# Filler matmuls counted step by step, and a new order for the attention of the 64-row query tiles

## The edit

Narrow units turn their probabilities at phase 8 in place of 10 (the split tile and last units did so already). The output product of a narrow unit is issued as 6 and 2 pieces (18 and 6 matmuls) at phases 15 and 16, in place of 5 and 3 pieces (15 and 9 matmuls) at phases 15 and 20 (15 and 16 in the split tile). `copy_o` stays at phase 13. The number of filler matmuls of a step is now computed from the columns and the nanoseconds that its other matmuls are put at, between 0 and 4, in place of 4 or none; so the input-projection steps get 2 each, half-empty fold steps 1, some latent steps 1 to 3. ScalarE issues `copy_probs` after the state's copies of the step instead of ahead of them, and waits twice more at the end of the wide tile.

```diff
--- before.py
+++ after.py
@@ -59,20 +59,21 @@
 PHASES = {P: dict(project_rope=0, project_first=1, copy_q=1, rotate_first=1, scores_latent=3, scores_rope=3, row_max=3,
                   exponent=4, normalise=4, turn_probs=9, copy_probs=9, values=11, copy_o=11, output_first=14),
           HALF_P: dict(project_rope=1, project_first=1, project_last=2, copy_q=2, rotate_first=1, rotate_last=2,
-                       scores_latent=4, scores_rope=5, row_max=5, exponent=6, normalise=6, turn_probs=10,
-                       copy_probs=10, values=12, copy_o=13, output_first=15, output_last=20)}
-SPLIT_PHASES = dict(low_q=2, turn_probs=8, copy_probs=8, low_probs=9, output_last=16)
-OUTPUT_FIRST = {P: C, HALF_P: 5}
+                       scores_latent=4, scores_rope=5, row_max=5, exponent=6, normalise=6, turn_probs=8,
+                       copy_probs=8, values=12, copy_o=13, output_first=15, output_last=16)}
+SPLIT_PHASES = dict(low_q=2, low_probs=9)
+OUTPUT_FIRST = {P: C, HALF_P: 6}
 SPLIT = len(TILES) - 2
 SPLIT_UNIT = FIRST[SPLIT]
 SPLIT_KEYS = TILES[SPLIT][0]
 SPLIT_STEP = SPLIT_KEYS + HALF_P - 1
 AT_END = {P: {1: dict(turn_probs=7, copy_probs=7, values=9, copy_o=9, output_first=12)},
           HALF_P: {2: dict(output_first=17, output_last=18),
-                   1: dict(turn_probs=8, copy_probs=8, values=10, copy_o=10, output_first=14, output_last=15)}}
+                   1: dict(values=10, copy_o=10, output_first=14, output_last=15)}}
 SPLIT_AT_END = {2: dict(copy_o=12, output_first=14, output_last=15),
                 1: dict(values=14, copy_o=14, output_first=16, output_last=16)}
 WARM = 4
+FILL_CYCLES, FILL_NS, FILLER = 900, 650, (107, 2 * P)
 WARM_LATENTS = (8, 6)
 WARM_DRAIN = 8
 WARM_MIX = (4, 24, 8, 6)
@@ -848,16 +849,44 @@
                         project_rope(g)
 
 
-            busy = set(range(GI_STEP, GI_STEP + N_GI))
-            busy.update(FOLD_STEP + FOLD_PACE * head + k for head in range(NH) for k in range(3))
-            for at, parts in parts_at.items():
-                if any(name in ("project_rope", "project_first", "project_last", "scores_latent", "scores_rope",
-                                "turn_probs", "values", "output_first", "output_last") for name, _ in parts):
-                    busy.add(at)
-            for end, q in LATENTS.items():
-                phases = LATENT[TILES[q][1]]
-                busy.update(range(end + 1, end + phases["kv"][1] + 1))
-                busy.update(end + r for r in (*phases["sums"], phases["spread"]))
+            def fillers(t):
+
+                loads = []
+                if 0 <= t - GI_STEP < N_GI:
+                    loads.append((430, 460))
+                head, k = divmod(t - FOLD_STEP, FOLD_PACE)
+                if 0 <= head < NH:
+                    loads.append((720, 690) if k == 0 else (530, 460))
+                q, r, phases = latent_at(t)
+                if r is not None:
+                    groups = sum(r == at for at in (*phases["q"], *phases["kv"]))
+                    width = TILES[q][1]
+                    loads.append((groups * (420, 640)[width == P], groups * 12 * width))
+                    if r in (phases["keys"], *phases["sums"], phases["spread"]):
+                        loads.append((300, 200))
+                for name, g in parts_at.get(t, ()):
+                    q, _ = UNITS[g]
+                    width, end, chunks = TILES[q][1], sum(TILES[q]), len(key_chunks(q))
+                    column = 35 if width < P else 55
+                    atoms = OUTPUT_FIRST[width]
+                    if name in ("project_first", "project_last") or name == "project_rope" and rope_leads(g):
+                        loads.append((9 * column, 9 * width))
+                    elif name == "scores_latent":
+                        loads.append((5 * end // 4 + 30, 3 * end) if q >= SPLIT else (5 * end // 3 + 100, 9 * end // 5))
+                    elif name == "scores_rope":
+                        loads.append((5 * end // 3 + 150, 9 * end // 5 + width))
+                    elif name == "turn_probs":
+                        loads.append((117 * chunks, 64 * chunks))
+                    elif name == "values":
+                        loads.append((170 * chunks, 384 * chunks) if q >= SPLIT else (330 * chunks, 230 * chunks))
+                    elif name == "output_first":
+                        loads.append((3 * atoms * column, 3 * atoms * width))
+                    elif name == "output_last":
+                        loads.append((3 * (2 * C - atoms) * column, 3 * (2 * C - atoms) * width))
+                ns, cycles = (sum(load[i] for load in loads) for i in range(2))
+                if not loads:
+                    return WARM
+                return max(min((FILL_CYCLES - cycles + FILLER[1] - 1) // FILLER[1], (FILL_NS - ns) // FILLER[0]), 0)
 
             pe.wait_ge(cleared, 1)
             pe.wait_ge(filled, 2)
@@ -879,10 +908,10 @@
             pe.wait_ge(w_split[2], C)
             for t in range(T):
                 between(t)
-                if t not in busy:
+                if (count := fillers(t)) > 0:
                     if t > 0:
                         pe.wait_ge(turned, 4 * t)
-                    stay_warm(rz_bank[0:1, 2 * P:4 * P], w_high[:, 0, 0:2 * P], WARM)
+                    stay_warm(rz_bank[0:1, 2 * P:4 * P], w_high[:, 0, 0:2 * P], count)
                 step(t)
 
             last = len(TILES) - 1
@@ -1067,6 +1096,8 @@
 
             def output_high(g):
                 act.wait_ge(pv_mm, g + 1)
+                if g == FIRST[1] - 2:
+                    act.wait_ge(tr_mm, g + 2)
                 if g >= 2:
                     act.wait_ge(y_mm, g - 1)
                 act.activation(o_parts[:, g % 2, 0], o_out(g), ACT.Copy).then_inc(o_high, 1)
@@ -1076,6 +1107,8 @@
                 act.wait_ge(tr_mm, g + 1)
                 if g >= 2:
                     act.wait_ge(pv_mm, g - 1)
+                if g == FIRST[1] - 1:
+                    act.wait_ge(o_done, g)
                 whole = [k for k, rows in chunks if rows == P]
                 part = chunks[-1] if chunks[-1][1] < P else None
                 out = split_prob[:, g % 2, 0] if UNITS[g][0] >= SPLIT else prob_t[:, g % 2]
@@ -1127,8 +1160,6 @@
                 for name, g in sorted(parts_at.get(t, ()), key=lambda part: part[0] == "copy_o"):
                     if name == "copy_o":
                         output_high(g)
-                    elif name == "copy_probs":
-                        copy_probs(g)
                     elif name == "exponent":
                         exponent(g)
                     elif name == "copy_q":
@@ -1136,6 +1167,9 @@
 
             def after_state(t):
 
+                for name, g in parts_at.get(t, ()):
+                    if name == "copy_probs":
+                        copy_probs(g)
                 if 0 <= t - ABS_STEP < 2 * NPIECE and (t - ABS_STEP) % 2 == 0:
                     abs_sums((t - ABS_STEP) // 2)
                 if 0 <= t - LAT_W_STEP < 4 * C and (t - LAT_W_STEP) % 2 == 0:
```

## The program it belongs to

```python
# per sequence (4 of them), T = D = 512
def cell(h, x):                       # GRU, 512 dependent steps
    gi, gh = x @ W_ih + b_ih, h @ W_hh + b_hh
    r = sigmoid(i_r + h_r); z = sigmoid(i_z + h_z)
    n = tanh(i_n + r * h_n)
    return (1 - z) * n + z * h
hs = scan(cell, cond, x)
# causal attention with latent queries and keys, 16 heads, on the 512 states
q  = (rmsnorm(hs @ w_q_a) @ w_q_b)    # per head 128 + 64 (rotary)
kv = rmsnorm(c_kv) @ w_kv_b
x  = x + softmax(mask(q k^T * scale)) v @ w_out
# then mixing of 8 block sums, layer norm, and a feed-forward block with ternary weights
x  = x + ffn(layernorm(x + mix(x)))
```

## Baseline

| | before |
|---|---|
| median of three runs | 1518.23 us |
| the profiled execution | 1516.58 us, span 1514.8 us (core 2) |
| spans of the eight cores | 1499.9 to 1514.8 us |
| mean granted TensorE clock, by core | 0.970 (core 2) to 0.984 (core 4) |
| busy share of the span, core 2 | PE 95%, weight loads 73%, VectorE 78%, ScalarE 59% |
| line 743 (turned probabilities), 1300 to 1380 us | idle before it 7.4 us in 5 waits, ended by VectorE line 1406 |
| line 743, 600 to 1060 us | idle before it 0.4 us in one wait for each of three tiles |

### Profiler output for the unedited kernel

How to read it: one execution, slowest core, us unless ns; L and a number is a source line. 1 busy time by engine, 2 the same in 40 slices (tenths; PEclk the granted TensorE clock), 3 DMA queues, 4 the chain that set the end, 5 groups by cost and what they waited for, 6 DMA issues and landing times. The chain is left out here.

```text
span 1514.8 us, 94251 instructions; the slowest of 8 cores (1499.9 to 1514.8 us)
## 1 busy us (share of the span) xinstructions
PE 1444.6 (95%) x38365; PEld 1106.2 (73%) x38365; DVE 1186.9 (78%) x9175; ACT 891.6 (59%) x5752; POOL 33.6 (2%) x63
## 2 busy tenths in 40 slices
PE   5999999999999999999999999999999999999998
PEld 5777777777777777777777776777777776666677
DVE  3766778888888888888888988888888767776743
ACT  4676777766556555666556655665556555554322
POOL 0000010000000000000000000000000000000000
PEclk9988999999999999999999999999999989998989
DMA  6232334431100000011000100000000000000300
GB/s 181 80 83 72 119 98 128 129 95 48 35 25 15 25 25 25 25 30 31 26 25 25 36 25 20 30 26 25 25 25 28 8 4 4 4 4 29 143 2 15
DMA packets 34324, 68.16 MB, mean 45 GB/s; under 512 B 5216, under 2 KB 17760, under 8 KB 33504
## 3 DMA queue, kind: packets, MB, share of 16 engines
q1 hardware_dynamic: 30048, 49.53, 10.9%
q0 software_dynamic: 3840, 12.59, 2.8%
HBM read 55.29 MB, written 6.82 MB: 41 GB/s over the span
## 5 line engine op out<-in xcount | busy, mean ns | idle before, releaser
L1214 DVE STREAM_TRANSPOSE turn<-bank 128x64 f32<-128x64 f32 x2048 | 409.4, 233 | 175.8 <-PE bank L551 166.1
L560 PEld LDWEIGHTS pair<-h_parts,late 128*128 128x128 f16 x8192 | 433.9, 96 | 118.8 <-issue 112.1
L953 ACT ACTIVATE n_coef<-pre 128x2 f32<-128x2 f32 x1024 | 206.5, 206 | 468.3 <-DVE pre L1220 468.3
L560 PE MATMUL pair<-h_parts,late 128*128 128x2 f16 x8192 | 479.0, 165 | 0.0
L563 PE MATMUL pair<-h_parts,late 128*128 128x4 f16 x8192 | 472.4, 165 | 0.0
L563 PEld LDWEIGHTS pair<-h_parts,late 128*128 128x128 f16 x8192 | 439.4, 96 | 0.0
L543 PE MATMUL bank<-late,h_parts 128*2 128x256 f16 x8192 | 322.2, 276 | 30.2 <-DVE h_parts L1235 15.1
L551 PE MATMUL bank<-late,h_parts 128*2 128x256 f16 x8192 | 322.1, 278 | 0.1
L1220 DVE TENSOR_REDUCE pre<-turn 128x2 f32<-128x6 f32 x2048 | 269.4, 132 | 1.3
L543 PEld LDWEIGHTS bank<-late,h_parts 128*2 128x2 f16 x8192 | 127.6, 81 | 178.1 <-DVE h_parts L1235 109.7
L1235 DVE TENSOR_TENSOR_SCAN h_parts<-h_coef,pair 128x16 f16<-128x16 f32 x1024 | 191.9, 188 | 49.7 <-ACT pair L960 3.5
(11 more groups left out here) (225 smaller groups left out, 1505.0 us busy)
## 6 DMA issues: line engine op xcount, KB each, us to landing
raw<-in_ffn POOLq DMA_DIRECT2D x48, 256.0 KB, 3.0
raw<-in_ffn SPq DMA_DIRECT2D x48, 256.0 KB, 2.9
late<-tern_scratch SPq DMA_DIRECT2D x3, 2048.0 KB, 14.8
fold_in<-in_fold SPq DMA_DIRECT2D x16, 320.0 KB, 3.0
fold_in<-in_fold SPq DMA_DIRECT2D x16, 256.0 KB, 2.8
wqk_mem<-in_w_hh SPq DMA_DIRECT2D x4, 768.0 KB, 12.2
tern_scratch<-abs_out SPq DMA_DIRECT2D x24, 128.0 KB, 1.8
tern_scratch<-tern_piece SPq DMA_DIRECT2D x24, 128.0 KB, 1.8
```

The costliest lines, as they stand in the source:

```text
L560: pe.matmul(terms[:, 1:5:2], w_low[:, c, RZ + m * P:RZ + m * P + P], h_parts[:, c, 6:7].to_broadcast([P, 2]), start=(m % 2 == 0 and c == 0 ...
L953: act.activation(n_coef[:, chunks, 3], pre[:, 0, chunks], ACT.Tanh, scale=0.5 / UP).then_inc((r_and_s, s_rest)[half], 1)
L1214: dve.transpose(turn[:, i, HALF_CHUNKS[half], 1:33], rz_bank[:, i * P + half * HALF_P:i * P + half * HALF_P + HALF_P]).then_inc(turned, 1)
```

## On the chip

Slower: a run takes 3.6% more time than it did.

The changed kernel takes 1578.06 us (median of four runs, 1561.56 to 1635.93), before 1518.5 us (median of four). The ratio is 1.0364, 95% interval 1.0328 to 1.0400, so about +55 us: slower, as forecast. The other three runs of the changed kernel have a median of 1573.95 us, 2 us inside the upper end of the forecast range.

What follows compares the result with a forecast made beforehand. The prediction took the recurrence to bound the loop, with background work free while it fits the gap. Its terms summed as 1518 + 36 + 12 - 3 - 5 = 1558 us, range 1538 to 1576 us.

Steps and rivals of the forecast that it cites:

- 24 more units would get it: Narrow tiles: the split tile's wait on copy_o before the turned probabilities spreads to 6 units in each of 4 tiles.
- 36 us for them, 1.52 us each: New waits in 24 narrow units: 1.67 us each, less some 0.15 us for fewer transposes, +36 us in all.
- 12 us by a lower clock: Narrow units with the new waits: TensorE's idle lowers its clock, estimated at 0.5 us a unit, +12 us.
- 3 us gained in the step of scores: Step of scores and turned probabilities: loses 0.53 us of transposes, perhaps 0.2 us a unit beyond the gap in two tiles, -3 us.
- 5 us gained by the fillers of the input projection: Input-projection steps: fillers may lift the 0.80 clock of 100 to 150 us; with better filler spread elsewhere, -5 us.
- The other side: Narrow tiles: wait belongs to the split tile alone, fillers bring the loop's clock to 1.00; about 1500 us; faster given 0.04.
- the filler term: Input-projection steps: fillers may lift the clock, with better filler spread elsewhere, -5 us.
- the overrated relief: Step of scores and turned probabilities: fewer transposes, perhaps 0.2 us a unit beyond the gap in two tiles, -3 us.

## Afterwards

### Why the prediction came out as it did

The change made the kernel slower by 3.6% (1518.5 to about 1574 us). The main cause: in the narrow tiles (64 query rows, worked off in units that start every 6 steps) TensorE's transposes of the probabilities were moved from phase 10 to phase 8 of their unit, but the copy of the attention output of the unit before (`copy_o`), which has to free the shared PSUM bank, stayed at its phase 13, one step earlier. TensorE issues its background work ahead of the step and VectorE behind it, so one step of distance is none: TensorE stands still, with the next step of the recurrence behind it in its queue. The trace went from 10 such waits (11.7 us of idle) to 34 (45.2 us). With the old phases put back and all else kept the kernel took 1519.33 us (ratio 0.9997 to the kernel before, 0.9968 to 1.0025); with the copy moved one step earlier in place of that, it took 1506.06 us, 0.9% less than before.

The forecast was 1558 us, 1538 to 1576. Its steps, one by one:

- **The split tile (448 keys, the last narrow one in the loop) had this wait already, and 24 more units would get it.** Right, in mechanism and in count: 34 waits less 10.
- **36 us for them, 1.52 us each.** Nearly right. The turning step (the one that holds the transposes) grew by 1.36 us in the tiles of 192 and 256 keys (2.52 to 3.88) and by 1.46 in the others (2.52 to 3.98), 12 units each, 33.8 us. The 4.25 us that I priced it by, from one start of line 543 to the next, is typical of the split tile, but I set it against an ordinary step of another tile, 2.58 us, where the same step of the split tile takes 2.67 us without the wait.
- **12 us by a lower clock, as TensorE idles more.** The direction was right, the size was short. It was 13.5 us in these tiles on the median core. But the metric is the slowest of eight cores, and time at half clock in these tiles ran from 10 to 109 us by core, with the same waits on each. With ten filler matmuls put into each of the waits the clock of these tiles went from 0.92 back to 1.00 and the kernel took 1543.2 us, about 31 us less, 5 of them (median core) in the split tile, whose waits are old. The Trainium skill ("TensorE: Matmul & The Clock Gate", section "A second HAM failure mode: psum-queue depth-cycling") tells of short idles between groups of matmuls that come often enough to make the clock swing between its two levels; this trace agrees, with idles of 1.33 us (45.2 / 34) and a clock of 0.92 against 1.00 once they are filled.
- **3 us gained in the step of scores, which loses the transposes.** Too high: that step fell by 0.11 us in the steady units of the 320- and 384-key tiles (2.79 to 2.68, 2.90 to 2.79), some 1 us in all.
- **5 us gained by the fillers of the input projection.** This step failed, even in sign. The clock there did rise, from 0.94 to 1.00 throughout, but two fillers of 0.11 us behind a 0.62 us projection overran a gap of 0.73 us, and 72 steps grew from 2.52 to 2.63 us: 189.5 us in place of 182.8, +6.7 us. Put alone into the kernel of before, these fillers gave the same 189.5 us. I had asked whether fillers lift the clock and not whether the gap has room for them.
- **The other side, about 1500 us because the wait belongs to the split tile alone,** did not come about; the same order of issue gave the same wait in every narrow tile.

The sum was 1558 us where 1574 was measured. Of the 16 us missing, 11.7 are the filler term (-5 against +6.7) and 2 the overrated relief. Against them stand the 2 us by which the waits were overpriced and 2.5 us gained in the tile of 128 rows (202.2 to 199.7), where the time at half clock fell from 7.7 us to none. That leaves some 7 us, which I put down to the clock of the slowest core; this is a remainder and no measurement of its own, though in the changed kernel the slowest core lies 7.6 to 23.7 us behind the median one, and 7 us in the profiled run before. So the direction and the main mechanism were foreseen, while a term with the wrong sign and one too small left the measured time 2 us inside the range; that it stayed inside is in part luck.

### What to carry to other kernels

When background work is spread over the steps of a chain, look at where each engine issues it: ahead of the step on one and behind it on another makes a distance of one step worth nothing, and a wait there blocks the chain itself. Before moving a part to an earlier phase, list what frees its buffer and move that along; here one number made the difference between 1574 and 1506 us. A filler is free only up to the idle time of its own step, so read that gap first, and an unavoidable idle may be worth filling for the clock alone.

### What the runs showed of the hardware

With idles of 1.33 us on average (45.2 / 34), one in every six steps, TensorE ran at half clock for 50 us of the four narrow tiles of 192 to 384 keys (mean of eight cores), and for none with the idles filled. On the eight cores of the changed kernel 48 stretches at half clock begin in these tiles, and each of the 48 begins in a step that holds one of the new waits; there are 192 such waits, so most pass at full clock. The clock records hold two levels only, 1.00 and 0.50, as the Trainium skill says in "TensorE: Matmul & The Clock Gate", section "What's actually happening". The cores share their fate only in part. At the first of the new waits in the 320-key tile all eight dropped to half clock, but with equal programs and equal waits the time at half clock in these tiles was 10 us on core 2 and 109 us on core 3, and their spans 1547.7 and 1580.3 us. Why one core falls more often than another was not tried.
